# Adding expert rows to the output in DRAM, with all eight shared blocks beside the routing

**Trace summary.** The page is one execution under the profiler, slowest core; times in us unless marked ns, Lnnn a source line. Parts: engine busy times, 40 slices in busy tenths (PEclk is TensorE's granted clock), DMA queues, the critical chain, the costliest instruction groups (busy, mean ns, idle before and its releaser), DMA issues.

```text
span 1083.5 us, 22523 instructions
## 1 busy us (share of the span) xinstructions
PE 961.1 (89%) x6381; PEld 811.3 (75%) x6381; DVE 775.1 (72%) x2237; ACT 575.0 (53%) x1349; POOL 358.4 (33%) x551
## 2 busy tenths in 40 slices
PE   4999999999996759999999999876788889999974
PEld 3667667676664448999999999865677679999963
DVE  3677777777753436888888888876656658888767
ACT  1588888888884523343443443326355266666521
POOL 1011111111110013454454453533777514444510
PEclk9999999999998869999999999999989989999987
DMA  6776858668700421011010010001333214444293
GB/s 166 152 152 136 160 106 167 134 140 161 170 2 2 148 88 39 26 32 45 25 50 25 25 50 25 7 4 53 130 124 103 93 60 123 127 125 129 86 350 117
DMA packets 85873, 104.40 MB, mean 96 GB/s; under 512 B 15070, under 2 KB 75438, under 8 KB 85808
## 3 DMA queue, kind: packets, MB, share of 16 engines
q1 hardware_dynamic: 77616, 81.91, 30.8%
q0 software_dynamic: 7632, 21.05, 5.3%
q10 hardware_dynamic: 560, 0.66, 0.2%
HBM read 38.50 MB, written 57.62 MB: 89 GB/s over the span
## 4 chain that ended last, share of the span: by engine, by line
PE 46%; DVE 10%; ACT 4%; issue 3%; POOL 1%; DMA 1%; DVEq 0%; POOLq 0%; ACTq 0%
PE c_out L1334 3%; PE c_turned L1345 3%; PE c_hidden L1338 3%; PE c_mlp L1338 3%; PE c_hidden L1340 3%; PE c_hidden L1339 3%; PE c_cross L1334 3%; PE c_mlp L1340 2%; PE c_mlp L1339 2%; PE m_gate L2144 2%; PE m_gate L2146 2%; PE m_gate L2145 2%; PE c_scores L1334 2%; DVE x_all L2013 2%; PE c_turned L1334 1%
## 5 line engine op out<-in xcount | busy, mean ns | idle before, releaser
L1614 POOL DMA_INDIRECT expert_out<-early_weights,aim x71 | 69.8, 984 | 101.6 <-DVE aim L1951 86.5
L1150 ACT ACTIVATE f_hidden<-c_hidden,f_b 128x256 f32<-128x256 f32 x128 | 53.7, 470 | 74.3 <-PE c_hidden L1340 74.3
L1338 PE MATMUL c_mlp<-f_w_hi,f_hidden_hi 128*128 128x256 f32 x256 | 80.9, 316 | 8.7 <-DVE f_hidden_lo L1268 8.7
L1605 POOL DMA_INDIRECT sorted_rows<-m_z,slot_i x64 | 73.4, 1147 | 31.9 <-issue 16.0
L1338 PE MATMUL c_hidden<-y2T_hi,f_w_hi 128*128 128x256 f32 x256 | 78.0, 305 | 0.0
L1340 PE MATMUL c_hidden<-y2T_hi,f_w_lo 128*128 128x256 f32 x256 | 73.1, 285 | 0.0
L1339 PE MATMUL c_hidden<-y2T_lo,f_w_hi 128*128 128x256 f32 x256 | 73.1, 285 | 0.0
L1340 PE MATMUL c_mlp<-f_w_hi,f_hidden_lo 128*128 128x256 f32 x256 | 72.7, 284 | 0.0
L1339 PE MATMUL c_mlp<-f_w_lo,f_hidden_hi 128*128 128x256 f32 x256 | 72.7, 284 | 0.0
L757 PE MATMUL ps_probT<-ident,prob 128*77 128x128 f32 x512 | 68.8, 279 | 3.7 <-ACT prob L488 3.2
L605 DVE TENSOR_REDUCE mx<-ps_scores 128x8 f32<-128x616 f32 x64 | 50.8, 794 | 27.9 <-PE ps_scores L691 27.8
(11 more groups left out here) (336 smaller groups left out, 3089.4 us busy)
## 6 DMA issues: line engine op xcount, KB each, us to landing
sorted_rows<-no_row SPq DMA_DIRECT2D x15, 2322.0 KB, 13.8
m_z<-sorted_rows SPq DMA_DIRECT2D x71, 129.0 KB, 2.1
early_weights<-expert_chunks SPq DMA_DIRECT2D x8, 640.0 KB, 4.3
combT<-combineT_all SPq DMA_DIRECT2D x16, 256.0 KB, 2.3
slT<-slots_all SPq DMA_DIRECT2D x16, 256.0 KB, 2.5
out<-x_all SPq DMA_DIRECT2D x8, 512.0 KB, 2.9
x_all<-x SPq DMA_DIRECT2D x15, 256.0 KB, 13.1
f_w_stage<-L_xattn_w SPq DMA_DIRECT2D x4, 512.0 KB, 3.6
```

The lines of the kernel that those rows point to most:

```text
L1150: last = act.activation(hf[:, q % 2, j, :], psH[:, q % 2, j, :], ACT.Relu, bias=fb1[:, c_:c_ + 1])
L1338: pe.matmul(out, lh, rh, start=start, stop=False, skip_group_check=shared)
L1605: pool.indirect_dma_start(out=sorted_rows[:, :], in_=zn[:, s % 3, t, :], in_offset=None, out_offset=bass.IndirectOffsetOnAxis(ap=slot_i[:, ...
L1614: pool.indirect_dma_start(out=expert_out[:, :], in_=xo[:, i % 3, :], in_offset=None, out_offset=bass.IndirectOffsetOnAxis(ap=aim_i[:, i % ...
```

**Starting point.**

| what | us |
|---|---|
| time, median of 3 (lowest to highest) | 1085.46 (1081.65 to 1088.5) |
| the profiled execution's own time | 1085.24 |
| its span | 1083.5 |
| TensorE busy (PE) | 961.1 (89%) |
| VectorE busy (DVE) | 775.1 (72%) |
| ScalarE busy (ACT) | 575.0 (53%) |
| GpSimd busy (POOL) | 358.4 (33%) |

**Task.**

```python
xf = layernorm(x).reshape(-1, 256)                    # 4096 tokens
scores = softmax(xf @ gate_w.T)                       # 8 experts
top_vals, top_idx = top_k(scores, 2)
w_dense = zeros((T, 8)).at[arange(T)[:, None], top_idx].set(top_vals)
h = einsum('td,ehd->teh', xf, W1)
y, g = split(h, 2, axis=-1)                           # 192 each
eo = einsum('teh,edh->ted', y * silu(g), W2)
z = einsum('te,ted->td', w_dense, eo) + gated_mlp(xf, Ws1, Ws2)   # shared: 384 hidden
x = x + tanh(g_ffn[1]) * z.reshape(x.shape)
```

**Patch.**

- The shared MLP of all eight blocks runs beside the routing. One list, `order`, gives the sequence of steps on all engines; each step has a stage, and turn t does a step of stage s for block t - s, so that a block passes over four turns.
- The router's weight of a row is computed in its block (nine steps on VectorE, one tanh on ScalarE) and travels with the row, which has 260 elements in place of 258.
- The block with its shared result is stored to `out` right after its shared MLP. In the expert loop ScalarE multiplies the tile by its weights, and GpSimd's indirect transfer adds the rows to `out` in DRAM. `expert_out`, the reading back and `combine` are gone. `out` has 1024 spare rows in front, for rows of a tile that belong to no token.
- Two adds of which rows may meet must not overlap. An add always waits for the landing of the add three before; it waits for the two just before it only where a table (13 more steps on VectorE) says that the expert changes and that the two experts have tokens of a common block there.
- Twelve semaphores are given a first count by twelve small transfers, and the spare rows are cleared by one transfer at the start.

```diff
+ROW = D + 4                                  # was D + 2
+def unrolled(eng, order, steps, n):
+    for t in range(n + max(step[0] for step in order)):
+        for stage, name, *part in order:
+            if name in steps and 0 <= t - stage < n:
+                steps[name](t - stage, *part)
...
+            sp.dma_start(self.out[0:SPARE, :].rearrange("(p r) d -> p r d", p=P), spread(no_row[:, :, 0:D], 1, SPARE // P)).then_inc(rows_cleared.sem, 16)
...
-        FIRST, LAST = [0, 1, 3, 4, 6, 7], [2, 5]
+        AHEAD, ROUTE, SHARED, LATE = range(4)
+        order = [(ROUTE, "z_hi"), (SHARED, "tanh"), (LATE, "expert_lo"), (SHARED, "hidden_lo", 0), (ROUTE, "z_lo"),
+                 (LATE, "down", 1), (LATE, "expert_hi"), (SHARED, "hidden_hi", 0), (AHEAD, "scatter"),
+                 (SHARED, "silu", 1), (LATE, "down", 2), (AHEAD, "rows_in"), (SHARED, "silu", 2), (ROUTE, "logits"),
+                 (SHARED, "hidden", 1), (ROUTE, "later_rstd"), (AHEAD, "zf_out", 0), (SHARED, "hidden_hi", 1),
+                 (SHARED, "up", 2), (LATE, "result"), (ROUTE, "top_two"), (SHARED, "hidden_hi", 2),
+                 (SHARED, "table"), (AHEAD, "turn_z", 0), (ROUTE, "up", 0), (SHARED, "hidden", 2),
+                 (AHEAD, "turn_z", 1), (SHARED, "hidden_lo", 1), (ROUTE, "ranks"), (SHARED, "down", 0),
+                 (ROUTE, "later_stats"), (SHARED, "hidden_lo", 2), (ROUTE, "places"), (ROUTE, "silu", 0),
+                 (AHEAD, "zf_out", 1), (ROUTE, "up", 1), (ROUTE, "hidden", 0), (ROUTE, "weights")]
+        def added(eng, i):
+            eng.wait_ge(xo_out[i % XO].sem, 16 * (i // XO + 2))          # XO = 12
...
 sync:
+            def base_out(b):
+                sp.wait_ge(res_done.sem, b + 1)
+                sp.dma_start(Y[:, b], X[:, b]).then_inc(o_out.sem, 16)
...
 gpsimd:
+            for j in range(XO):
+                pool.dma_start(self.begun[j:j + 1, :], halves[0:1, :]).then_inc(xo_out[j].sem, 16)
             rstd(0)
...
+            pool.wait_ge(o_out.sem, 16 * NBLK)
+            pool.wait_ge(table.sem, 4)
             for i in range(XT):
+                if i % 16 == 0:
+                    word = pool.value_load(turns_i[0:1, i // 16:i // 16 + 1], min_val=0, max_val=2 ** 20 - 1)
                 pool.wait_ge(aim_done.sem, i + 1)
                 pool.wait_ge(xo_ev.sem, i + 1)
-                pool.indirect_dma_start(out=expert_out[:, :], in_=xo[:, i % 3, :], in_offset=None, ...)
+                if i >= 3:
+                    added(pool, i - 3)
+                turn = (word >> (i % 16)) & 16
+                for k in (i - 1, i - 2):
+                    if k >= 0:
+                        pool.wait_ge(xo_out[k % XO].sem, turn + 16 * (k // XO + 1))
+                        alone(pool)
+                pool.indirect_dma_start(out=self.out[:, :], in_=xo[:, i % XO, :], in_offset=None, compute_op=ALU.add,
+                                        out_offset=bass.IndirectOffsetOnAxis(ap=aim_i[:, i % AIMS:i % AIMS + 1], axis=0))\
+                    .then_inc(xo_out[i % XO].sem, 16)
...
 scalar:
             def x_out(i):
                 act.wait_ge(xd_mm.sem, i + 1)
-                if i >= 3:
-                    act.wait_ge(xo_out[i % 3].sem, 16 * (i // 3))
-                act.copy(xo[:, i % 3, :], xY[:, i % 2, 0, :]).then_inc(xo_ev.sem, 1)
+                act.wait_ge(aim_done.sem, i + 1)
+                if i >= XO:
+                    added(act, i - XO)
+                act.mul(xo[:, i % XO, :], xY[:, i % 2, 0, :], weight[:, i % AIMS:i % AIMS + 1]).then_inc(xo_ev.sem, 1)
...
 vector:
+            def weights(f):
...
-            def combine(c_):
-                b = TURN[c_]
-                dve.wait_ge(res_done.sem, c_ + 1)
-                for i in range(2):
-                    dve.wait_ge(back_in[i][c_].sem, 16)
...
-                    for t in range(BT):
-                        n = b * BT + t
-                        last = dve.scalar_tensor_tensor(out=X[:, b, t, :], in0=back[c_][:, i, t * D:(t + 1) * D], scalar=gw[:, n, i:i + 1],
-                                                        in1=X[:, b, t, :], op0=ALU.mult, op1=ALU.add)
...
 tensor:
-                        last = pe.matmul(psR[:, t, :], zf[:, k, t * P:(t + 1) * P], router[:, k, :], start=(k == 0), stop=(k == KD - 1))
+                        last = pe.matmul(psR[:, t, 0:NE1], zf[:, k, t * P:(t + 1) * P], router[:, k, :], start=(k == 0), stop=(k == KD - 1))
...
+            unrolled(pe, order, dict(turn_z=turn_z, logits=logits, ranks=ranks, up=up, down=down), NBLK)
             pe.wait_ge(table.sem, 3)
```

More of the change, by code:

```diff
@@ L38 @@
 XG = -(-XT // 8)
-ROW = D + 2
+XF = -(-XT // 16)
+XO, AIMS, WEIGHT_STEPS = 12, 16, 9
+SPARE = 8 * P
+ROW = D + 4
 ROWS = NE1 * TOKENS + 14 * P
@@ L1482, in phase_d @@
         pack_i = sb("tile_experts", [P, XG], mybir.dt.int32)
-        aim, aim_i = sb("aim_f", [P, 6]), sb("aim", [P, 6], U32)
-        tsum, gw = sb("top_sum", [P, NT]), sb("top_gated", [P, NT, 2])
+        extra, weight, aim_i = sb("weight_second", [P, AIMS]), sb("weight", [P, AIMS]), sb("aim", [P, AIMS], U32)
+        tsum = sb("top_sum", [P, BT])
+        bits, turns_f, turns_i = sb("bits", [P, 16]), sb("expert_turns_f", [P, XF]), sb("expert_turns", [P, XF], mybir.dt.int32)
         sg, hf = sb("silu", [P, 2, TB]), sb("m_hidden", [P, 2, TB])
@@ L1490, in phase_d @@
         experts_i, token_i, rung_i, tile_i = (numbers[:, n:n + size] for n, size in ((0, NE1), (8, NT), (8 + NT, NT), (8 + 2 * NT, XT)))
[L1492 to L1497, removed]
+        lane_i = numbers[:, 8 + 2 * NT + XT:8 + 2 * NT + XT + SPARE // P]
+        xo = early[:, 0:XO * D].rearrange("p (s d) -> p s d", d=D)
+        past = early[:, XO * D:XO * D + XT * NE1].rearrange("p (i e) -> p i e", e=NE1)
+        shifted = early[:, XO * D:XO * D + 8 * XG].rearrange("p (g k) -> p g k", k=8)
+        rungs = early[:, XO * D + XT * NE1:XO * D + (XT + NT) * NE1].rearrange("p (e n) -> p e n", n=NT)
+        met = zf[:].rearrange("p k q -> p (k q)")[:, 0:XT * NE1].rearrange("p (i e) -> p i e", e=NE1)
+        turned_flags = early[:, XO * D + (XT + NT) * NE1:XO * D + (XT + NT) * NE1 + 16 * XF].rearrange("p (g k) -> p g k", k=16)
         psT, psR = self.ps(c, "m_turned", [P, TB]), self.ps(c, "m_router", [P, BT, P])
@@ L1517, in phase_d @@
         t_step = sig("m_table_step")
-        table, gate_exp, gate_w = sig("m_table"), sig("m_gate_exp"), sig("m_gate_w")
+        table, weight_step, tanh_done = sig("m_table"), sig("m_weight_step", WEIGHT_STEPS), sig("m_tanh")
         xz_in = [sig(f"x_z_in{j}", 1, 16) for j in range(BT)]
-        aim_f_done, aim_done = sig("x_aim_f"), sig("x_aim")
+        extra_done, aim_done = sig("x_weight_second"), sig("x_aim")
         xt_mm, xh_done, xl_done, xu_mm, xs_ev, xm_done = (sig(f"x_{n}") for n in ("zt_mm", "zh", "zl", "up_mm", "silu", "mul"))
@@ L1535, in phase_d @@
-        kept = expert_out.rearrange("(i j p t) d -> p i j (t d)", i=2, j=NBLK, p=P)
+        xo_out = [sig(f"x_added{j}", 1, 16) for j in range(XO)]
+        o_out = sig("m_o_out", 1, 16)
+        CHUNKS = NBLK * SC
+        AHEAD, ROUTE, SHARED, LATE = range(4)
[8 more added lines that the diff above has]
+                 (AHEAD, "zf_out", 1), (ROUTE, "up", 1), (ROUTE, "hidden", 0), (ROUTE, "weights")]
@@ L1545, in sync_last @@
                 sp.dma_start(self.stage_expert(e), ins["expert_chunks"][:, e]).then_inc(stage_in[e % 2].sem, 16)
+                if e >= 4:
+                    base_out(e - 4)
+            for b in range(NE1 - 4, NBLK - 1):
+                base_out(b)
             for j in range(3):
@@ L1552, in sync_last @@
                     sp.wait_ge(xt_mm.sem, i - BT + 1)
-                    sp.wait_ge(aim_f_done.sem, i - BT + 1)
+                    sp.wait_ge(aim_done.sem, i - BT + 1)
                 sp.dma_start(zn[:, 0, i % BT, :], sorted_rows[bass.ds(r, P), :]).then_inc(xz_in[i % BT].sem, 16)
+                if i == BT - 1:
+                    base_out(NBLK - 1)
             sp.wait_ge(wel_done.sem, NE1)
[L1556 to L1562, removed]
             sp.wait_ge(o_out.sem, 16 * NBLK)
+            for i in range(XT - XO, XT):
+                added(sp, i)
         def gpsimd_last(pool):
             pool.wait_ge(third["mixed"].sem, NB)
-            pool.memset(router[:], 0.0)
             pool.memset(onesb[:], 1.0)
@@ L1599, in gpsimd_last, with scatter @@
             rstd(1)
-            for s in range(NBLK):
-                pool.wait_ge(slot_done.sem, s + 1)
-                pool.wait_ge(tag_done.sem, s + 1)
+            for k in range(16):
+                pool.memset(bits[:, k:k + 1], float(2 ** (k + 4)))
+            def scatter(b):
+                pool.wait_ge(slot_done.sem, b + 1)
+                pool.wait_ge(tag_done.sem, b + 1)
                 for i in range(2):
                     for t in range(BT):
[L1605 to L1609, removed]
+                        pool.indirect_dma_start(out=sorted_rows[:, :], in_=zn[:, b % 3, t, :], in_offset=None,
```

(186 more changed lines are left out.)

140 lines of the change are left out of this document (34 added, 106 removed).

**Outcome.** Faster: a run takes 3.0% less time than it did.

The changed kernel takes 1053.98 us (median of 4, 1050.69 to 1055.86), the kernel before 1086.98 us in the same comparison: ratio 0.9696, 95% interval 0.9645 to 0.9748. The profiled execution has a span of 1048.9 us.

What follows compares the result with a forecast made beforehand. TensorE's work was taken to bound routing and expert loop, with a removable tail behind: 1083.5 - 48 + 16 + 3 + 4 = 1058.5, so about 1060 us, 8 in 10 between 1042 and 1082; faster by over 1% 0.78.

Steps and rivals of the forecast that it cites:

- The ending: After the expert loop: the tail from 1031.2 us on, 52 us, goes; 4 to 5 for the last add; gain 48 us.
- The routing stage: Routing with shared blocks, ahead of the expert loop: 145 us in place of 129, 16 back, plus about 3 at its end.
- six moved units: Three units for each of two shared blocks move into routing: 4.0 us each at full clock, 24 us of TensorE work.
- table and weights: End of the routing stage: thirteen further table steps on VectorE and nine weight steps per block cost about 3 us.
- the 104.9 us: TensorE's busy time in the 129 us of routing and six shared blocks before; with six units added, 129 us.
- the fill: Routing stage: the new order, staggered over eleven turns, expected filled at nearly 90%, so 145 us for 129 of TensorE work.
- The small transfers: Twelve issued by GpSimd before the first rstd, on the chain: 537 ns each, 6.4 us, of which 4 counted.
- The expert loop: GpSimd's 983 ns and a landing under 5 us keep the wait for the add three before below TensorE's pitch.
- The strongest way to the other side: Expert loop: slow adding in DRAM, GpSimd's pitch 2.7 us rather than 2.1, 71 tiles give back 43 us: 1100 us.

**Why the prediction was right.**

The forecast was 1060 us, between 1042 and 1082, faster; 1053.98 was measured. The main cause: the changed kernel ends 8.9 us after its last add starts, where the kernel before ran 54.5 us on from its last scatter, and the work that hid in that time, the shared MLP of two blocks, was put into the routing stage for 7.8 us, because the new order leaves TensorE no gap in the middle of that stage (busy for 93.0 of 93.0 us at full clock, where it had been busy for 73.0 of 84.5 at 0.94).

- **The ending: forecast 48 us gained, measured 45.6.** Right. With the reading back, the sums and the late stores put back behind the new order, the kernel took 1083.8 us, the time of the kernel before (ratio 0.9974, 0.9943 to 1.0005): its ending took 39.8 us. So the adds are worth 30.9 us of the ending, and the other 14.7 had gone without them, with the shared blocks that left it. What was missed is the end itself: the forecast took 4 to 5 us for an add and the closing waits, an add lands in 3.9 us (median), but the program ends 8.9 us after the last one starts.
- **The routing stage: forecast 16 us for six moved units and 3 for table and weights, measured 7.8 for all.** Right in direction, too large. The forecast added six units (a unit is one 128-wide chunk of a block's shared MLP) of 4.0 us to the 104.9 us for which TensorE had been busy, and took the stage as filled to nearly 90%. The unit was about right and the fill was 90.2% (124.63 of 138.17), though no row stood behind it. The mis-sized term is the 104.9 us, taken over as if it were fixed: it came from a stage with waits, of which 17.0 us ran at half clock and held 14.67 us of that work. In the new order 15.07 us run at half clock, most of them waiting, and hold only 6.25 us of work. At the pace of the rest, 0.153 and 0.156 us a matmul, TensorE's work would be some 98 us before and 122 after, 24 us for six units; this is an estimate from these sums. Measured it rose by 19.7 us, to 124.6. The 3 us for the table stood beside the fill, but the table's 4.8 us of new steps lie in a wait of TensorE, which the fill already counts.
- **The order was credited with less than it does.** With the steps in the order of the kernel before and the new ending, the routing stage took 180.5 us and the kernel 1097.9, slower than before the change. Neither half as it was run gains alone: the new order with the old ending is at the old time (it still paid some 6 us for the small transfers that only the adds need), the new ending with the old order is 1.3% behind it (0.7 to 1.8), and both together gain 3.0%.
- **The small transfers: 4 us counted of 6.4, measured 6.4.** The price per transfer was right and all of it lay on the chain: 31.75 us for a stretch that took 25.34 before. Issued later, where GpSimd waits for the first scatter, they cost nothing there (25.15 us).
- **The expert loop: forecast unchanged, measured 1.6 us longer.** Right. The strongest way to the other side, a GpSimd pitch of 2.7 us, did not come: an add takes GpSimd 1.55 us and 1.86 from one to the next, under TensorE's 2.09. It was nearer than the forecast had it, which took the plain scatter's 983 ns for the add. Most of the 1.6 us lies at the loop's end: the last add starts 2.2 us after its tile is weighted (1037.81 to 1040.01), since the adds keep their 1.86 us; the last scatter of before started 1.1 us after its tile was copied (1027.95 to 1029.05). With plain scatters the loop was 1.4 us shorter and the kernel not faster.

The terms as measured sum to -45.6 + 7.8 + 6.4 + 1.6 = -29.8 us, and the trace shows 4.8 more ahead of the stages that the change touches; the medians differ by 33.0. The forecast's terms sum to -25: that it came so near is in part luck, for the routing stage was taken 11.2 us too dear and the other three terms together 6.4 us too cheap.

The rule that made the waits necessary stands in the Trainium skill, page "DMA: Bandwidth & Descriptors", section "Rules for kernel authors": an accumulating transfer reads its destination and writes it later, and nothing holds the bytes in between. No run here took a wait away, so no trace shows it; the traces show only that the waits kept here cost TensorE nothing.

**What to carry to other kernels.**

Work that hides under a tail is not free to move: before a tail is taken away, look whether the stage that must take its work in has gaps, and plan the order of that stage together with the removal, since here each half, as it was run alone, gained nothing or lost. Work measured in a stage with gaps is not a fixed amount: part of it may have run at half clock. Here an order in which neighbouring steps belong to different blocks kept TensorE busy for 93 us without a gap, where one that follows a block step by step left it idle for 39.5 of 180.5. An accumulating scatter replaced reading back and summing without slowing the loop, with GpSimd's time per transfer (1.86 us here, not the plain scatter's 1.3) under the loop's pitch of 2.09; a loop with a shorter pitch was not run.

**What the runs showed that was not expected.**

- A gap of TensorE is paid twice. In the routing stage with the old order TensorE idled 39.5 us and its 781 matmuls took 141.0 us at a mean clock of 0.87; in the new order it idled 13.5 us and 780 took 124.6 at 0.94. The matmuls got longer in the stretches at half clock (1.2 GHz of 2.4): the old order has 48.4 us of these, with 34.61 us of matmuls, the new one 15.07 with 6.25. The other matmuls took about 0.16 us each in both orders. In one case a wait of 4.00 us ended at 807.28 us, and the clock was at half from 807.8 to 814.6. The Trainium skill, page "TensorE: Matmul & The Clock Gate", section "HAM oscillation — how this bites in real kernels", describes a kernel in which TensorE's waits for transfers between groups of matmuls let the clock fall; the stages here agree, with waits for VectorE and ScalarE.
- A kernel that ends on indirect transfers ends late. The bytes of the last add had moved by 1044 us (the DMA row of 1035 to 1048.9 us, in 40 slices, is empty behind the twenty-fourth), and the program ends at 1048.9; with plain scatters as the last transfers 10.1 us pass from the last one's start. The longest landing that the profile gives, 8.6 and 8.4 us, against medians of 3.9 and 2.4, would fit the last transfer in both. The kernel before, which ends on stores, ends 0.4 us after its last store has landed (1080.18 + 2.9 against 1083.5). What the 5 us from the last bytes to the end are was not tried.
```profile
DMA  8821989504996008970097970000000000000000
```
- Eight columns instead of 128 in the router's matmuls save little: 251 ns in place of 276 ns each (275 in a stretch at full clock, as the 251 were).
